# Four product-and-sum instructions of an attention kernel made into one product and one sum

### What is the reference?

```python
q = heads(hidden_states @ W_q)                       # x: (2, 2048, 640), 20 heads of 32
k_t, v_t = heads(text_ehs @ W_k), heads(text_ehs @ W_v)   # 150 text tokens
probs_t = softmax(einsum('bhsd,bhtd->bhst', q, k_t) * attn_scale)
text_out = einsum('bhst,bhtd->bhsd', probs_t, v_t)
attn_scores = einsum('bhsd,bhnd->bhsn', q, k_ip) * attn_scale   # 4 extra tokens
qsem = _l2norm(einsum('bhst,bte->bhse', probs_t, text_ehs))
sem = einsum('bhse,bne->bhsn', qsem, _l2norm(ip_ehs))
probs_ip = softmax(attn_scores + 0.5 * sem) * spatial_mask
out = (text_out + einsum('bhsn,bhnd->bhsd', probs_ip, v_ip)) @ W_out + b_out + hidden_states
```

### Which lines change?

`group_dots` made, head by head, a product of 150 columns in PSUM with the exponentials, written over `e`, and its sum. Now one instruction makes the product of all four heads (600 elements in a partition), and after a wait for it one reduction makes the four sums from `e` in SBUF. A new semaphore, `weighed`, counts the products; ScalarE's copy of the statistics waits for it in place of `dots`, which counts the sums as before.

```diff
@@ scalar engine, copy_stats
-                act.wait_ge(dots, i + 1)
+                act.wait_ge(weighed, i + 1)
                 src = ps[:, BANK_N:BANK_N + 2, 0:2 * W].rearrange("p b (h w) -> p b h w", h=2)
                 dst = stats[:, u, g * HG:(g + 1) * HG, :].rearrange("p (b h) w -> p b h w", b=2)
                 copy(dst, src[:, :, :, 0:W_G]).then_inc(stats_ready, 1)
@@ vector engine, group_dots
                 dve.wait_ge(prod, i + 1)
-                for j in range(HG):
-                    lo = (j % 2) * W + W_G
-                    last = nc.vector.tensor_tensor_reduce(
-                        out=e[:, g, j, :], in0=ps[:, BANK_N + j // 2, lo:lo + T], in1=e[:, g, j, :],
-                        scale=1.0, scalar=0.0, op0=ALU.mult, op1=ALU.add,
-                        accum_out=ege[:, u, g * HG + j:g * HG + j + 1])
+                lanes = ps[:, BANK_N:BANK_N + 2, 0:2 * W].rearrange("p b (h w) -> p b h w", h=2)
+                mine = e[:, g].rearrange("p (b h) t -> p b h t", b=2)
+                nc.vector.tensor_tensor(mine, lanes[:, :, :, W_G:W_G + T], mine, ALU.mult
+                                        ).then_inc(weighed, 1)
+                dve.wait_ge(weighed, i + 1)
+                last = nc.vector.reduce_sum(ege[:, u, g * HG:(g + 1) * HG], e[:, g], AX_X)
                 last.then_inc(dots, 1)
```

More of the change, by code:

```diff
@@ L237, in xattn_program @@
             sem(n) for n in ("z_link", "z_ready", "text_ready", "nsq_ready", "ninv_ready", "chain"))
-        ip_kept_ready, ip_ready = sem("ip_kept_ready"), sem("ip_ready")
+        ip_kept_ready, ip_ready, weighed = sem("ip_kept_ready"), sem("ip_ready"), sem("weighed")
         diff_ready, eip_ready, ipw_ready, pip_ready, pip_zero = (
```

### Where does the old version spend its time?

The page is one execution under the profiler, slowest core; times in us unless marked ns, Lnnn a source line. Parts: engine busy times, 40 slices in busy tenths (PEclk is TensorE's granted clock), DMA queues, the critical chain, the costliest instruction groups (busy, mean ns, idle before and its releaser), DMA issues.

```text
span 890.8 us, 25667 instructions
## 1 busy us (share of the span) xinstructions
PE 773.2 (87%) x8509; PEld 656.0 (74%) x8509; DVE 756.5 (85%) x2583; ACT 585.0 (66%) x1593; POOL 474.6 (53%) x734
## 2 busy tenths in 40 slices
PE   5996747899999999999999999999999999999785
PEld 3664547787877788878888887778787877788663
DVE  5538957999999999999999999999999999999872
ACT  1122858677777777777777777777777777777640
POOL 1211035565656666656666666656565656666552
PEclk9997969999999999999999999999999999999987
DMA  8473121222222222222222222222222222222100
GB/s 326 163 187 119 31 75 31 61 76 73 71 69 71 70 70 70 70 70 74 74 76 75 76 75 75 61 59 60 72 74 72 71 69 71 70 70 56 54 31 30
DMA packets 49892, 70.10 MB, mean 79 GB/s; under 512 B 15320, under 2 KB 31720, under 8 KB 49840
## 3 DMA queue, kind: packets, MB, share of 16 engines
q1 hardware_dynamic: 49840, 69.45, 26.2%
HBM read 36.41 MB, written 10.49 MB: 53 GB/s over the span
## 4 chain that ended last, share of the span: by engine, by line
PE 57%; DVE 17%; ACT 6%; issue 5%; SPq 1%; DMA 0%; POOL 0%; DVEq 0%; ACTq 0%; POOLq 0%
PE ps L1185 14%; PE ps L1221 11%; PE ps L1240 11%; DVE area L760 6%; PE ps L1197 6%; DVE area L925 6%; ACT area L709 5%; PE ps L1256 4%; DVE area L1002 3%; PE ps L1209 2%; PE ps L1247 2%; PE ps L1223 2%; PE ps L1173 2%; PE ps L1263 1%; SPq L378 1%
## 5 line engine op out<-in xcount | busy, mean ns | idle before, releaser
L603 ACT ACTIVATE area<-ps 128x512 f16<-128x512 f32 (+7 forms) x624 | 273.6, 462 | 149.3 <-PE ps L1256 45.0
L709 ACT ACTIVATE area<-ps,area,row_c 128x150 f32<-128x150 f32 x640 | 256.3, 484 | 49.5 <-DVE area L760 47.6
L1240 PE MATMUL ps<-t_main,area 128*128 128x187 f16 x1920 | 202.5, 246 | 3.5 <-ACT area L603 2.8
L1221 PE MATMUL ps<-wo_hl,area 128*128 128x320 f16 x960 | 163.8, 305 | 44.8 <-DVE area L1002 44.8
L501 POOL TENSOR_TENSOR area<-area,p_up 128x128 f32<-128x128 f32 x160 | 63.9, 400 | 248.4 <-ACT area L709 237.4
L1240 PEld LDWEIGHTS ps<-t_main,area 128*128 128x128 f16 x1920 | 156.5, 98 | 17.4 <-issue 11.4
L941 DVE CUSTOM_DVE_ANT_0 area<-ps,area 128x150 f32<-128x150 f32 x640 | 160.7, 305 | 9.3 <-PE ps L1247 9.2
L925 DVE TENSOR_REDUCE area<-ps 128x4 f32<-128x600 f32 x160 | 125.1, 782 | 45.9 <-PE ps L1197 38.8
L764 DVE SCALAR_TENSOR_TENSOR area<-ps,area 128x512 f16<-128x512 f32 (+2 forms) x256 | 158.4, 649 | 2.1 <-ACT area L603 1.5
L1221 PEld LDWEIGHTS ps<-wo_hl,area 128*128 128x128 f16 x960 | 91.6, 99 | 82.6 <-DVE area L1002 50.3
L1185 PE MATMUL ps<-area,wq_hl 128*128 128x128 f16 x2400 | 146.1, 220 | 3.2 <-DVE area L764 3.2
(11 more groups left out here) (110 smaller groups left out, 962.6 us busy)
## 6 DMA issues: line engine op xcount, KB each, us to landing
area<-area SPq DMA_DIRECT2D x512, 40.0 KB, 1.9
x_in<-in_x SPq DMA_DIRECT2D x32, 320.0 KB, 3.0
area<-in_x SPq DMA_DIRECT2D x32, 320.0 KB, 3.3
out<-area SPq DMA_DIRECT2D x32, 320.0 KB, 2.3
area<-in_L_xattn_W_k SPq DMA_DIRECT2D x2, 1280.0 KB, 10.3
area<-in_L_xattn_W_v SPq DMA_DIRECT2D x1, 2560.0 KB, 17.8
area<-in_L_xattn_W_k_ip SPq DMA_DIRECT2D x1, 2560.0 KB, 10.6
area<-in_L_xattn_W_v_ip SPq DMA_DIRECT2D x1, 2560.0 KB, 9.9
```

Of the source, the lines that this page charges most:

```text
L603: return nc.scalar.activation(o, i, ACT.Copy, scale=scale)
L709: last = nc.scalar.activation(e[:, g, j, :], src, ACT.Exp, bias=s_bias[:, par, j:j + 1], scale=row_c[:, u:u + 1])
L1221: nc.tensor.matmul(dst, oT[:, o_part, c, :], wo_hl[:, w_part, c, cols], start=((o_part, w_part) == PASSES[0] and c == 0), stop=False)
L1240: nc.tensor.matmul(ps[:, BANK_N + pr, hh * W:(hh + 1) * W], eT[:, par, e_part, j * P:(j + 1) * P], t_main[:, t_part, b, g * HG + j, :], st ...
```

### How long did it take before?

| | |
|---|---|
| time, median of 3 runs | 891.6 us (890.7 to 892.49) |
| profiled execution, span | 890.8 us |
| TensorE busy | 773.2 us (87%) |
| VectorE busy | 756.5 us (85%) |
| ScalarE busy | 585.0 us (66%) |
| GpSimd busy | 474.6 us (53%) |
| chain that ended last, by engine | PE 57%, DVE 17%, ACT 6%, issue 5% |
| group maxima (L925), 160 of them | start from 116.0 to 853.1 us |
| the four product-and-sum instructions (L941) | 640 of 305 ns mean |

### What did the forecast say?

The kernel was taken as bound by TensorE and VectorE, both nearly full, passing work to and fro. Of 83 us added, free time left 46, less some 4 for the earlier copy: 933 us, range 910 to 953.

### What happened to the run time?

Change in run time: +2.1%.

The changed kernel takes 910.98 us (median of 4, 910.04 to 912.11) against 892.05 us for the kernel before in the same runs: 18.9 us more, a ratio of 1.0209, 95% interval 1.019 to 1.0228. It is slower, as forecast, and the time lies at the low edge of the range of 910 to 953, but the rise is less than half of the 41 us that were forecast.

What follows compares the result with a forecast made beforehand.

Steps and rivals of the forecast that it cites:

- The added work: VectorE in the main loop: two passes and a wait, 1.56 us against 1.04, add 0.52 us a group, 83 us in all.
- VectorE's free time: Main loop: of 0.35 us free a group VectorE keeps about a third, gives up 0.23, leaving 0.29 us a group, 46 us.
- The earlier copy: ScalarE's copy of the statistics comes 0.25 us earlier where ScalarE waits for them, giving back some 4 us.
- The holds beside GpSimd: Scaling of the maxima, 1.03 us held against 0.23 elsewhere; a later start might miss such holds; no term in the sum.
- strongest way to the other side: Scaling misses GpSimd's holds and earlier copy frees TensorE, so added work vanishes: about 888 us; faster given 4%.

### Why the prediction had the direction right and the size wrong

The change puts more work on VectorE, and the kernel is slower for it: that mechanism was right. The size, 41 us forecast and 18.9 measured, failed at one step: the instructions that GpSimd holds up were taken as fixed.

**The added work.** Forecast: two passes over 600 elements, 0.77 and 0.75 us, and 0.04 between them, in place of 1.04 us, so 0.52 us a group. Measured: product 0.772 us, sum 0.778, 0.03 between. The pair occupies 1.50 us on the mean of the 160 groups where the four fused instructions occupied 0.98, so 84 us in all: 78.5 of busy time and 5.5 of gaps inside the pair. The step held. Both of its terms were 0.06 us too long, the old one because it was timed up to the start of ScalarE's copy, and the difference came out right. Four fused product-and-sum instructions of 150 elements start 0.23 us apart, so they pass 600 elements once, while a product and a separate sum pass them twice; fewer instructions were no saving.

**VectorE's free time.** Forecast: it gives up two thirds of its free time, 37 us. Measured: its idle time fell by 33.2 us, from 134.3 to 101.1, with the 5.5 us of new gaps in it, so its other waits gave up 38.7. The step held too. With the sum over only two of the four heads, about 36 us of added work, the kernel took 892.84 us against 891.06: the first part of the work disappears, somewhat over half of it in waits, and of what comes after a part is paid. In the chain that ended last VectorE went from 17% to 43% and TensorE from 57% to 29%.

**The earlier copy.** Forecast: ScalarE's copy of the statistics, released by the product and not by the sum, gives back 4 us. With the copy waiting for the sum again the kernel took 912.57 us against 910.98, 1.6 us more with overlapping intervals. But there GpSimd's normalization moved as well, and the scaling of the maxima lost 18.3 us of holds beside it (83.5 to 65.2 us busy), so the term by itself stays open. VectorE's idle time rose by 7.5 us there, which gives an estimate of about 8 us for the term: not what kept the price low.

**The holds beside GpSimd.** This is the step that failed. The scaling of the maxima, 4 elements in a partition, takes 0.23 us, but up to 1.5 where GpSimd's addition of the residual or its normalization of x, over 640 elements, runs. The prediction had these holds only in its strongest way to the other side, all or nothing, and the forecast sum left them as they were. In these traces a hold ends when GpSimd's instruction ends, however late VectorE comes to it: all 58 such holds in each of the two traces end 0.02 to 0.03 us behind GpSimd's instruction. In one group, VectorE's instruction started 0.06 us after GpSimd's addition of the residual and lasted 1.50 us before the change, and started 0.46 us after it and lasted 1.10 with the change. On the mean it started 0.12 us behind GpSimd before and 0.40 after. So an instruction that comes later is held for less, and added work ahead of a hold is paid by it just as by a wait. But this slack stood in VectorE's busy time, not in its idle time: the scaling's busy time fell from 99.3 to 83.5 us. A small instruction behind the sums, over 20 elements, shrank too, from 10.3 us to 4.2 in all: before, 30 of its 32 instances were held until the end of a GpSimd instruction of 0.43 us, and with the change none was.

The main cause of the outcome, then: the change passes 600 elements twice where they were passed once, which adds 0.52 us of VectorE's time to each of 160 groups, 84 us. Of it 38.7 us go into VectorE's waits, and 25.8 us are made up by other instructions that got shorter, 18.6 of them at the scaling and 4.4 at the small instruction behind the sums (counted without overlaps). The 19.5 us left are what the profiled span grew by. The forecast had the 84 as 83 and the 38.7 as 37; the 25.8 it had at nothing. With GpSimd's three long instructions cut to 32 of 640 columns the holds of the scaling are gone, and there the same change costs 36.7 us (836.19 to 872.86) in place of 18.9, near the 41 of the forecast, whose sum let no hold shrink. The replaced instructions add the same busy time there, 78.9 us. That the cut moves other work as well keeps this pair of runs from giving the share of the holds exactly.

The Trainium skill, SBUF — State Buffer, "Who interferes with whom", says that VectorE and GpSimd share a pair of ports which one instruction locks to its end, and that a VectorE instruction with two SBUF inputs contends with a GpSimd instruction that reads SBUF, and so can a `tensor_scalar` in a 2-port mode, while a `tensor_reduce` does not. The trace agrees in part: `tensor_scalar` and a `scalar_tensor_tensor` with two SBUF inputs were held until GpSimd's end (1.50 us each), and the new sum from SBUF took 777 to 779 ns in all 160 groups. Whether the `tensor_scalar` ran in that mode no run shows. One measurement differs, and it decides: beside GpSimd's power over 10 elements in a partition (1.96 us, both inputs in SBUF) the scaling was not held. 60 scalings started while it ran, and each took 0.22 to 0.23 us, as `tensor_scalar` and as `scalar_tensor_tensor` with two SBUF inputs.

Not settled is what the earlier copy is worth by itself, and which of GpSimd's instructions hold: some over 128 and 640 elements in a partition did in these traces, the power did not hold the scaling.

### What carries over to other kernels?

Before fused product-and-sum instructions are merged into wider ones, count the elements that each form passes, and take the pitch between starts (here 0.23 us), not the listed duration (0.305), as the price of the old ones. When work is added to an engine that is nearly full, its slack is the idle time and also the stretched part of instructions that are held by another engine: list the durations of one line from least to most (here 0.23 to 1.50 us), and count what lies above the least as room that a later start can give back. Then ask whether the other engine moves too: with ScalarE's copy later, GpSimd's normalization came later as well, 28 holds vanished (the scaling's busy time fell from 83.5 to 65.2 us), and the kernel was no faster. The reverse holds for a gain: work saved ahead of a hold is partly lost in a longer hold.

### What was not expected of the hardware?

Three GpSimd instructions of 1.25 to 1.54 us a tile, on an engine busy 53% of the span, were worth 55 us in the kernel before: with them cut short it took 836.19 us in place of 890.89, by the holds and by GpSimd's own shorter work together, which this run doesn't separate, and TensorE's busy share in the stretch from 400 to 500 us rose from 91 to 98%. GpSimd's power of 1.96 us, the longest of its instructions in the loop, did not hold the scaling: in the kernel before it ran from 461.63 us, and the scaling took 0.23 us at 461.87, as did all 60 scalings that started beside it. A GpSimd instruction of only 0.43 us did hold a VectorE instruction, 30 times of 32. A `scalar_tensor_tensor` in place of `tensor_scalar` escaped none of the holds (98.5 us busy against 99.3).
